# A graph attention row turned in the step that masks it, and a tile's weights inside the row's copies

### Which function is being tuned?

```python
x = x + gnn(layernorm(x), adj, W, a)
x = x + ffn(layernorm(x), Wq_pk, pk_keys, Wq, keys_table, values_table, Wo)

def gnn(h, adj, W, a):
    Wh = h @ W
    e = Wh @ a[:128] + (Wh @ a[128:]).T
    e = where(e > 0, e, 0.2 * e)
    att = softmax(where(adj > 0, e, -9e15), axis=1)
    return elu(att @ Wh)

def ffn(x, ...):                      # 8 heads of 128
    q = (x @ Wq) * 128 ** -0.5
    scores, ind = product_key_topk(x, Wq_pk, pk_keys)   # top 16 of 128 twice, top 16 of 16 x 16, softmax
    k = einsum(scores, keys_table[ind])
    v = einsum(scores, values_table[ind])
    return causal_softmax(q @ k.T) @ v @ Wo
```

### What was edited?

In the steps with a graph row, the row is now masked, exponentiated, turned and multiplied in the even step, behind the attention of tile i - 2 on TensorE and ScalarE; it is added to x in the odd step, behind `mix(4)` on VectorE, and normalized in the next even step. In the even step the weights of tile i + 2 (`weights`) are taken inside the copies of the graph row, ahead of the last but one; in the odd step they stay where they were. The leaky part of the next row (`row_relu`) moves behind the exponentials of the odd step. In all 52 steps VectorE takes the denominator of tile i - 2 at the start of the step instead of its end, and in those without a graph row the exponentials may start behind the fourth copy. The work itself is the same.

```diff
--- before.py
+++ after.py
@@ -280,13 +280,16 @@
             r = i // 2 + AHEAD
             return r if first and i % 2 == 0 and r < NT else None
-        def row_turned(first, i):
+        def row_ended(first, i):
             r = i // 2 + AHEAD
             return r if first and i % 2 == 1 and r < NT else None
-        def row_ended(first, i):
+        def row_normed(first, i):
             r = i // 2 + AHEAD - 1
             return r if first and i % 2 == 0 and r < NT else None
+        def rows_turned_before(i):
+            return min(AHEAD + (i + 1) // 2, NT)
         def weights_of(first, i):
@@ -301,12 +304,12 @@
             row_turns[r] = turns
             turns += GC
         for i in range(DUO + NT):
-            if row_turned(True, i) is not None:
-                row_turns[row_turned(True, i)] = turns
-                turns += GC
             if i >= 2:
                 tile_turns[i - 2] = turns
                 turns += chunks(True, i - 2)
+            if row_masked(True, i) is not None:
+                row_turns[row_masked(True, i)] = turns
+                turns += GC
         def row_turn(r, c):
             return row_turns[r] + c
@@ -489,6 +492,9 @@
                         turn(c + 1)
                     if c == 0 and r >= 1:
                         pe.wait_ge(h_ready, r)
+                    if c == 0 and r > AHEAD:
+                        pe.wait_ge(o_ready, 2 * (r - AHEAD) - 1)
                     pe.wait_ge(pT_ready, n + 3)
                     for b in range(min(C, NT - C * c)):
                         j = C * c + b
@@ -547,9 +553,9 @@
                     for c in range(n):
                         if c + 1 < n:
                             turn(i, c + 1)
-                        if c == 0 and row_turned(first, i + 2) is not None:
-                            pe.wait_ge(h_ready, row_turned(first, i + 2) + 1)
+                        if c == 0 and first and i < DUO - 2:
+                            pe.wait_ge(h_ready, rows_turned_before(i + 2))
                         pe.wait_ge(pT_ready, tile_turn(h, first, i, c) + 3)
                         for b in range(min(C, tile(first, i) + 1 - c * C)):
                             j = C * c + b
@@ -599,7 +605,7 @@
                     find_sims(tile(first, i + 3), weights, sims_bank(first, i))
                 for i, there in steps_of(first, last):
-                    r, e, w = row_turned(first, i), row_ended(first, i), weights_of(first, i)
+                    m, e, w = row_masked(first, i), row_normed(first, i), weights_of(first, i)
                     if there(-3):
                         project(i - 3)
                     if there(3):
@@ -609,13 +615,13 @@
                             pe.wait_ge(wq_loaded[own(first, i)], 16 if duo(first, i) else head_of(h, first, i) * 16)
                         mm(ps_q, wq_now[:, own(first, i), :], xT[:, tile(first, i) * P:(tile(first, i) + 1) * P],
                            start=True, stop=True).then_inc(q_ps, 1)
-                    if r is not None:
-                        graph_row(r)
                     if there(-2):
                         attend(i - 2)
                     if e is not None:
                         pe.wait_ge(q_ready, i + 1)
                         turn_norm2(e)
+                    if m is not None:
+                        graph_row(m)
                     if there(0):
                         score(i, there(3))
                     if there(-2):
@@ -693,8 +699,10 @@
                                      bias=gneg[:, r % 2:r % 2 + 1], accum_out=gsum[:, r % 2:r % 2 + 1])\
                     .then_inc(g_exp, 1)
-            def row_out(r):
+            def row_out(r, between=None):
                 for c in range(GC):
+                    if between and c == GC - 2:
+                        between()
                     n = row_turn(r, c)
                     w = min(C, NT - C * c) * P
                     act.wait_ge(pv_done, n + 1)
@@ -749,6 +757,7 @@
             norm2_out(1)
             act.wait_ge(top_done, 1)
             early_sims(2)
+            deviations(3, slice(2, 3))
             def section(h, first, last):
                 base, cbase = base_of(h, first), chunk_base(h, first)
@@ -757,7 +766,7 @@
                     held(act, "act")
                 for i, there in steps_of(first, last):
                     q = i % 2
-                    m, r, e, w = (row_masked(first, i), row_turned(first, i), row_ended(first, i),
+                    m, r, e, w = (row_masked(first, i), row_ended(first, i), row_normed(first, i),
                                   weights_of(first, i))
                     def values():
@@ -767,20 +776,16 @@
                     late = not first and i == 1
                     if there(-1) and not late:
                         values()
-                    if e is not None:
-                        deviations(e + 1, slice(e, e + 1))
+                    if r is not None:
+                        deviations(r + 1, slice(r, r + 1))
                     if there(3):
                         act.wait_ge(top_done, base + (i + 2))
                         sims_out(base + (i + 3), 1 - q, sims_bank(first, i))
                     if there(0):
                         act.wait_ge(q_ps, base + (i + 1))
                         nc.scalar.activation(qT[:, :], ps_q, ACT.Copy, scale=SCALE).then_inc(q_ready, 1)
-                    if there(2):
+                    if there(2) and m is None:
                         weights(base + (i + 2), q)
-                    if r is not None:
-                        row_out(r)
-                        if r + 1 < NT:
-                            row_relu(r + 1)
                     def exponentials():
@@ -792,7 +797,7 @@
                             .then_inc(p_ready, 1)
-                    early = not duo(first, i) and there(-2) and there(-1) and chunks(first, i - 2) >= LONG
+                    early = m is None and r is None and there(-2) and there(-1) and chunks(first, i - 2) >= LONG
                     if there(-2):
                         for c in range(chunks(first, i - 2)):
                             n = tile_turn(h, first, i - 2, c)
@@ -804,10 +809,6 @@
                             copy(prT[:, k, 0:width], psT[k][:, 0:width]).then_inc(pT_ready, 1)
                             if early and c == LONG - 1:
                                 exponentials()
-                    if e is not None:
-                        norm2_out(e)
-                    if m is not None:
-                        row_weights(m)
                     if there(-2):
                         act.wait_ge(rrec_ready, base + (i - 1))
                         act.wait_ge(pv_done, tile_turn(h, first, i - 2, chunks(first, i - 2) - 1) + 3)
@@ -815,8 +816,15 @@
                             .then_inc(o_ready, 1)
                     if late:
                         values()
+                    if e is not None:
+                        norm2_out(e)
+                    if m is not None:
+                        row_weights(m)
+                        row_out(m, lambda: weights(base + (i + 2), q))
                     if there(-1) and not early:
                         exponentials()
+                    if r is not None and r + 1 < NT:
+                        row_relu(r + 1)
                     if there(0):
                         t = tile(first, i)
                         act.wait_ge(k_ps, base + (i + 1))
@@ -1067,6 +1075,7 @@
             row_end(1)
             weigh2(weigh1(0, 0), 0)
             row_norm(1)
+            row_end(2)
             restart()
             def section(h, first, last):
@@ -1075,7 +1084,7 @@
                 for i, there in steps_of(first, last):
                     q = i % 2
                     done = [0]
-                    m, r, e = row_masked(first, i), row_turned(first, i), row_ended(first, i)
+                    m, r, e = row_masked(first, i), row_ended(first, i), row_normed(first, i)
                     def mix(k):
                         if not there(0):
@@ -1100,17 +1109,19 @@
                         else:
                             one.then_inc(kv_ready, 1)
-                    if e is not None:
-                        row_end(e)
-                    if m is not None:
-                        row_mask1(m)
+                    def tile_denominator():
+                        if there(-2):
+                            dve.wait_ge(p_ready, base + (i - 1))
+                            v.reciprocal(rrec[:, q:q + 1], rsum[:, q:q + 1]).then_inc(rrec_ready, 1)
+                    if duo(first, i):
+                        tile_denominator()
                     if e is not None:
                         row_norm(e)
                     if m is not None:
+                        row_mask1(m)
                         row_mask2(m)
                         row_mask3(m)
-                    if r is not None:
-                        row_denominator(r)
                     mix(0)
```

(9 more changed lines are left out.)

### What did one profiled run look like?

One profiled execution on the slowest core, in us unless ns is written; L12 is line 12 of the kernel. 1 busy time (PEld: TensorE's weight loads), 2 busy tenths in 40 slices (PEclk: granted clock), 3 DMA queues, 4 the chain that ended last, 5 costly groups with the idle time before them and its releaser, 6 DMA issues.

```text
span 4837.0 us, 54373 instructions
## 1 busy us (share of the span) xinstructions
PE 2818.0 (58%) x14056; PEld 2106.1 (44%) x14056; DVE 3424.0 (71%) x12471; ACT 1864.3 (39%) x4101; POOL 3210.0 (66%) x3340
## 2 busy tenths in 40 slices
PE   5444555555656755675566645674567556754667
PEld 4333444444445533454345524452345334543445
DVE  5677766665565777777777767786777777776774
ACT  3333343444444532353234423452245323442344
POOL 0765665544534677777777777777777777777774
PEclk9656777777778867897679967896689767986789
DMA  3443343333322333333333333333333333333332
GB/s 79 111 115 104 106 110 94 94 90 92 94 66 78 95 102 106 106 105 107 106 105 106 108 105 105 106 106 106 106 106 106 107 106 106 105 107 109 108 109 70
DMA packets 173873, 490.01 MB, mean 101 GB/s; under 512 B 55117, under 2 KB 62923, under 8 KB 170219
## 3 DMA queue, kind: packets, MB, share of 16 engines
q0 software_dynamic: 159744, 436.42, 31.5%
q1 hardware_dynamic: 13802, 49.92, 4.1%
HBM read 484.42 MB, written 1.70 MB: 101 GB/s over the span
## 4 chain that ended last, share of the span: by engine, by line
POOL 41%; issue 17%; PE 17%; DVE 14%; ACT 7%; DMA 3%; SPq 0%; POOLq 0%; DVEq 0%; ACTq 0%
POOL gath L419 41%; PE psO L556 5%; PE psS L578 5%; DVE psV L1096 4%; PE psO L495 3%; DMA gath<-in_kv_table,rowi 2%; DVE srow L916 2%; DVE rneg L1129 2%; ACT srow L692 1%; PE psT L537 1%; ACT short L790 1%; PE psT L481 1%; ACT srow L687 1%; DVE srow L925 1%; DMA srow<-in_adj 1%
## 5 line engine op out<-in xcount | busy, mean ns | idle before, releaser
L419 POOL DMA_INDIRECT gath<-in_kv_table,rowi x3328 | 3208.4, 964 | 1578.7 <-issue 994.9
L1096 DVE SCALAR_TENSOR_TENSOR psV<-gath,wmix,psV 128x256 f32<-128x256 f32 x2912 | 1397.9, 480 | 511.0 <-DMA gath<-in_kv_table,rowi 487.8
L556 PE MATMUL psO<-vals,prT 128*128 128x128 f32 x5616 | 988.4, 336 | 1298.4 <-ACT prT L641 1298.3
L556 PEld LDWEIGHTS psO<-vals,prT 128*128 128x128 f32 x5616 | 900.0, 245 | 1363.7 <-ACT prT L641 1274.7
L578 PE MATMUL psS<-keys,qT 128*128 128x512 f32 (+3 forms) x1568 | 859.3, 700 | 259.9 <-ACT keys L641 259.9
L641 ACT ACTIVATE prT<-psT 128x512 f32<-128x512 f32 (+3 forms) x979 | 510.8, 545 | 605.1 <-PE psT L537 468.4
L578 PEld LDWEIGHTS psS<-keys,qT 128*128 128x128 f32 x1568 | 316.7, 230 | 720.7 <-issue 264.5
L641 ACT ACTIVATE srow<-psS 128x512 f32<-128x512 f32 (+2 forms) x628 | 342.3, 553 | 432.2 <-PE psS L578 364.9
L726 ACT ACTIVATE fexp<-fin,fneg 128x16 f32<-128x16 f32 x208 | 64.0, 307 | 1070.1 <-DVE fneg L997 1070.0
L537 PE MATMUL psT<-ident,srow 128*128 128x128 f32 x2256 | 378.5, 302 | 0.0
L1129 DVE TENSOR_REDUCE rneg<-srow 128x1 f32<-128x3072 f32 (+25 forms) x162 | 324.7, 2005 | 50.6 <-ACT srow L641 50.6
(11 more groups left out here) (147 smaller groups left out, 4116.9 us busy)
## 6 DMA issues: line engine op xcount, KB each, us to landing
gath<-in_kv_table,rowi POOLq DMA_INDIRECT x3328, 2.8
srow<-in_adj SPq DMA_DIRECT2D x24, 1455.6 KB, 9.4
srow<-in_adj SPq DMA_DIRECT2D x23, 207.9 KB, 10.7
out_x<-xs SPq DMA_DIRECT2D x25, 64.0 KB
keys<-in_adj SPq DMA_DIRECT2D x1, 1455.6 KB, 14.3
vals<-in_adj SPq DMA_DIRECT2D x1, 1455.6 KB, 19.5
wq_now<-in_Wq SPq DMA_DIRECT2D x8, 64.0 KB, 2.4
wo_now<-in_Wo SPq DMA_DIRECT2D x8, 64.0 KB, 2.2
```

Source lines behind the costliest of these rows:

```text
L419: pool.indirect_dma_start(gath[:, q, k, :], None, kv_table, bass.IndirectOffsetOnAxis(ap=rowi[:, q, k:k + 1], axis=0))\
L556: one = mm(psO[:, 0:D], prT[:, turn_parity(first, i, c), b * P:(b + 1) * P], vals[:, own(first, i), j, :], start=(j == 0), stop=(j == tile ...
L1096: one = v.scalar_tensor_tensor(dst, gath[:, q, k, :], wmix[:, q, k:k + 1], kv_sum, ALU.mult, ALU.add)
```

### What were the times without the change?

| what | value |
|---|---|
| time, median of 3 runs | 4842.3 us (4837.74 to 4845.82) |
| the profiled execution's own time | 4838.81 us |
| its span in the trace | 4837.0 us |
| VectorE busy | 3424.0 us (71%) |
| GpSimd busy (the gathers) | 3210.0 us (66%) |
| TensorE matmuls busy | 2818.0 us (58%) |
| ScalarE busy | 1864.3 us (39%) |
| mean granted TensorE clock | 0.783 |

### What was expected?

A chain through ScalarE and VectorE was taken to bound the pairs of steps; 12 us by 23 pairs is 276 us, less a few for the row ended ahead of the first step: 4570 us, range 4510 to 4700 us.

### What happened to the run time?

| | time, median | range |
|---|---|---|
| before | 4843.1 us | 4837.74 to 4845.82 |
| after | 4542.4 us | 4541.08 to 4546.84 |

The account below looks back on a forecast made before the run.

Parts of the forecast that it names:

- What bounds the kernel: Where the change acts, no engine is full; a chain through ScalarE and VectorE bounds the pairs of steps.
- The 15.6 us go: Late pair: ScalarE copies the attention while VectorE masks, so its 15.6 us wait in front of the weights goes.
- a second point: VectorE's waits: the adjacency gets the odd step to land, and the row's end finds its input ready; no separate gain given.
- Two sides of one chain that don't add: ScalarE's 15.57 us wait and VectorE's 17 us of waits in a pair belong to one chain, so their savings don't add.
- A late pair at 59 to 62 us: Time from one graph row's exponential to the next in a late pair: 74.7 us before, 59 to 62 us expected.
- an early one near the gathers' 40.5 us: Early pairs gain less, as they come near the gathers, which need 20.2 us a step, 40.5 us a pair.
- 12 us by 23 pairs, 276 us: Each pair gains 8 to 15 us, 12 on average, by 23 pairs: 276 us; the row ended early costs a few.
- Nothing else moves: The five heads and more behind the stretch with graph rows stay as they are.
- The way to the other side: Long even step makes VectorE lose ScalarE's gain waiting for a tile's exponentials at the odd step: 4870 us; chance slower 0.04.

### Why was the prediction right?

The main cause: before, VectorE and ScalarE held each other up twice in a pair of steps with a graph row. ScalarE stood still 15.6 us in front of the softmax weights of tile i + 2, whose search VectorE reached only behind the mask, and the attention's copies and the row's exponential were in line behind it. VectorE in turn got through that mask late, behind waits for the exponential of the row before, for the adjacency and for rstd, 17 us a pair. The change takes both away, and 4843.1 us became 4542.4. Up to the end of the stretch with graph rows, moving the weights alone gave 77 us, the row's turn alone 56 us, and both 281 us: each half is worth little while the other wait is left. That VectorE's waits are the cost, and not the row's place in itself, shows in a kernel that still turns the row in the odd step: with the weights moved and the norm put behind the mask it took 4668.4 us, and with the adjacency loads left out as well 4593.3 us.

**What bounds the kernel.** The forecast said that a chain through ScalarE and VectorE bounds the pairs and no engine is full. That held: busy times stayed (VectorE 3424.0 and 3421.2 us), while a late pair fell from 74.7 to 58.7 us. The page on the architecture in the Trainium skill (Trainium Architecture — The Big Picture, Inside one NeuronCore) says that the engines run in parallel, each with an instruction stream of its own, and meet only at semaphores. The trace agrees: in a late pair before, TensorE was done with the inputs of ScalarE's next two copies at 1411.7 us, and ScalarE made neither before 1427.1 us, as one instruction ahead of them waited for VectorE for 15.6 us.

**The 15.6 us go.** Right as a sum, too simple as a cause. The forecast tied it to ScalarE's doing the copies while VectorE masks. With only the weights moved, a pair gained 3.4 us on average (5.3 us in the last five), since VectorE's waits stayed: in a late pair of that kernel it still waited 4.5 us for the exponential of the row before, 8.4 us for the adjacency and 11.4 us for rstd, in this order. The full gain needs these waits to go as well, which the forecast named as a second point and didn't price.

**Two sides of one chain that don't add.** The forecast set ScalarE's 15.6 us a pair beside VectorE's 17 us and took the gain to be about one of them. As to size that held, with 12 us a pair on average and 16.0 us in a late one. Among VectorE's own waits it is the same: leaving the adjacency loads out of the kernel before took away 98.6 us of wait in the stretch from 450 to 1250 us, but 93.6 us of it came back as a wait for rstd, and the kernel gained 13 us. What "don't add" hides is that the gains more than add. With the weights moved and the norm put behind the mask (4668.4 us), the same loads were worth 75 us (4593.3 us), all of it in the early and middle pairs: eleven early pairs fell from 570 to 504 us in sum, while the last five didn't get shorter (291 and 294 us), as there the wait for rstd took the place of that for the adjacency.

**A late pair at 59 to 62 us, an early one near the gathers' 40.5 us.** A late pair measured 58.7 us, just under the range. The first eight pairs behind row 3 measured 38.5 to 49.4 us. From 330 to 480 us GpSimd waited for row indices only 0.9 us in all, so there the gathers are the bound. They are longer in this stretch, 1064 ns each, than the 964 ns of the whole span that the forecast took; 32 of these with 0.30 us in front of each make 43.6 us a pair. These are GpSimd's waits in the kernel after:

```profile
POOL gath L422 <- issue: 32.6, 107, 0.3
POOL gath L422 <- DVE rowi L1042: 0.9, 3, 0.3
```

**12 us by 23 pairs, 276 us.** The trace shows 281 us by the end of the stretch with graph rows, and 12.2 us a pair between rows 6 and 25.

**Nothing else moves.** The forecast took all that lies behind the stretch with graph rows to stay as it is. This missed 20 us, the larger part of the distance from the forecast's 4570 us to the measured time. The six steps behind the last graph row run at 17 to 21 us instead of 20 to 24, as a tile's exponentials may now start there behind the fourth copy; VectorE's waits for the scores, up to 7.4 us before, are 3.8 us at most. With that condition put back the kernel took 4561.3 us. Part of it may be the clock that TensorE was granted there (0.88 before, 1.00 after). The diff showed the condition, and the forecast didn't follow it.

**The way to the other side.** The feared wait, VectorE at the start of a step for a tile's exponentials, is there: 8.71 us in a late pair, 119.7 us from 450 to 1250 us. It replaces waits of 221 us in the same stretch before, so VectorE loses less at the start of a step than it gains at the mask, and the kernel didn't become slower.

### What carries over to other kernels?

When two engines in program order wait for each other, look for both waits of the cycle before pricing either: take the pair's period, not the waits' lengths, and ask what ends last at each of the two places once the other is gone. Here a wait of 98.6 us was worth 13 us as long as another input came just behind it; in a kernel whose norm no longer stood in the mask's way, the same loads were worth 75 us, and only in the pairs where no other input came late. An instruction that waits long for another engine belongs behind everything whose inputs are already there; and a long piece of work placed one step earlier can pay mostly through what it releases for the next step (here the buffer for the adjacency, the row to be added to x, and its deviation), more than through the idle time that it fills.

### What did the runs show of the hardware?

In the six steps behind the graph rows, TensorE's granted clock was 0.88 on average in the kernel before and 1.00, the upper level throughout, in the kernel after, with the same matmuls in closer order (110.0 us of matmuls in 137 us before, 97.4 in 116 us after). It was 0.86 with only the start of a tile's exponentials in these steps put back, which cost 19 us. Part of these 19 us is probably the clock's answer to the shorter idle times, though no run held the clock and changed the order alone.

In early pairs after the change, a gather sometimes takes several times its usual 0.95 us:

```profile
395.67 7.39 POOL L422 DMA_INDIRECT gath<-in_kv_table,rowi  x1 [0.30 <-DVE rowi L1042]
403.36 0.94 POOL L422 DMA_INDIRECT gath<-in_kv_table,rowi  x1 [0.30 <-issue]
```

Three of these, at 220.6, 313.2 and 395.7 us, are 5.1 to 7.5 us long, some 17 us more than three usual ones. The kernel before has one, of 5.3 us at 141.5 us; the changed kernel with the old condition for the exponentials has six, and the one with the weights of the even step put back in front of the attention's copies seven, of 6.6 to 6.8 us. In VectorE's timeline they fall on the mask of a graph row:

```profile
395.67 1.89 DVE L919 TENSOR_SCALAR srow<-srow 128x3327 f32<-128x3327 int32 x1
397.48 3.83 DVE L924 SCALAR_TENSOR_TENSOR srow<-wh,srow 128x831 f32<-128x831 f32 x4
401.22 1.02 DVE L933 CUSTOM_DVE_ANT_0 srow<-srow 128x831 f32<-128x831 f32 x1
```

All the gathers above 4 us in the traces of the eight kernels, 17 of them, start at the most 2.4 us behind the start of VectorE's mask of a graph row, and end 0.8 us behind the first pass of its maximum (here 401.22 + 1.02 + 0.82 = 403.06 us, which is where the gather ends). So what holds them up is very probably VectorE's mask. Not every mask has one, and spans on GpSimd are rough; no run moved the mask away from the gathers alone.
